# 24 warm-up matmuls instead of 10 ahead of the projections, and ten more ahead of the second batch's transposes

## The diff under test

Ahead of the first transposes 24 instead of 10 matmuls of the identity are issued, into the same bank as before. Ten more are issued between the K projection and the transposes of batch 1, into the bank that batch 0's transposes used. No result is read from either.

```diff
-WARM_UPS = 10
+WARM_UPS = 24
+WAIT_UPS = 10
...
             pe.wait_ge(consts_ready, 4)
-            for n in range(WARM_UPS):
-                nc.tensor.matmul(bank(VP_BANK[0])[:, 0:P], ident[:], ident[:], start=True, stop=True)
+            def stay_awake(bank_free, passes):
+
+                for n in range(passes):
+                    nc.tensor.matmul(bank(bank_free)[:, 0:P], ident[:], ident[:], start=True, stop=True)
+
+            stay_awake(VP_BANK[0], WARM_UPS)
             transpose_x(0, XT_BANK[0])
             project_k(0)
             for c in range(DK):
                 project_q(0, c)
             project_k(1)
+            stay_awake(XT_BANK[0], WAIT_UPS)
             transpose_x(1, XT_BANK[1])
             for b in range(NB):
                 project_v(b)
```

## The computation

```python
def _L0_xattn_ref(tokens, context, Wq, Wk, Wv, Wo, bo):
    Q = _split_heads(tokens @ Wq)
    K = _split_heads(context @ Wk)
    V = _split_heads(context @ Wv)
    scores = jnp.einsum('bhnd,bhmd->bhnm', Q, K) * SCALE
    attn = jax.nn.softmax(scores, axis=-1)
    out = jnp.einsum('bhnm,bhmd->bhnd', attn, V)
    b, h, n, d = out.shape
    out = out.transpose(0, 2, 1, 3).reshape(b, n, h * d)
    return out @ Wo + bo
...
x = x + _L0_xattn_ref(_layernorm(x, axis=-1), ctx_768, ...)
x = x + _L0_ffn_ref(_layernorm(x, axis=-1), ...)   # silu(x wg) * (x wu), then wd; integer weights times 1/127
```

## The kernel as it stood

| what | value |
|---|---|
| time, median of 3 executions | 86.33 us (86.21 to 87.53) |
| time of the profiled execution | 85.87 us |
| its span on the slowest core (core 7) | 84.0 us |
| spans of the other cores | 81.2 to 83.9 us |
| busy on core 7 | TensorE 69.2 us, VectorE 57.3, ScalarE 46.5, GpSimd 42.9 |
| chain that ended last, by engine | GpSimd 30%, TensorE 29%, VectorE 14%, issue 11%, DMA 7%, ScalarE 4% |
| on that chain, by line | sum of squares (L308) 21%, K projections (L740) 3%, Q (L730) 3%, V (L753) 5% |

### One profiled run, no edit

The page is one execution under the profiler, slowest core; times in us unless marked ns, Lnnn a source line. Parts: engine busy times, 40 slices in busy tenths (PEclk is TensorE's granted clock), DMA queues, the critical chain, the costliest instruction groups (busy, mean ns, idle before and its releaser), DMA issues.

```text
span 84.0 us, 1620 instructions; the slowest of 8 cores (81.2 to 84.0 us)
## 1 busy us (share of the span) xinstructions
PE 69.2 (82%) x597; PEld 42.2 (50%) x597; DVE 57.3 (68%) x119; ACT 46.5 (55%) x88; POOL 42.9 (51%) x53
## 2 busy tenths in 40 slices
PE   2990269990999997999999999994899999999920
PEld 2980224740545432343434543651678877888600
DVE  4847693359804899889889997173777795286630
ACT  4304751153225598989989989937334547445500
POOL 5962458049960500069999999998003466200000
PEclk9999999999569999999999999999999999999996
DMA  0889710139919999600000000000000000012012
GB/s 2 176 251 261 260 49 0 31 99 181 124 9 124 184 220 243 158 9 0 12 0 0 4 0 8 0 0 0 0 4 8 0 0 0 0 62 70 0 62 70
DMA packets 5049, 5.63 MB, mean 67 GB/s; under 512 B 624, under 2 KB 4336, under 8 KB 5040
## 3 DMA queue, kind: packets, MB, share of 16 engines
q1 hardware_dynamic: 3376, 3.74, 17.2%
q0 software_dynamic: 1440, 1.44, 11.3%
q10 hardware_dynamic: 224, 0.33, 1.8%
HBM read 4.59 MB, written 0.52 MB: 61 GB/s over the span
## 4 chain that ended last, share of the span: by engine, by line
POOL 30%; PE 29%; DVE 14%; issue 11%; DMA 7%; ACT 4%; DVEq 0%; POOLq 0%
POOL w_sq L308 21%; PE banks L923 9%; DMA x<-in_x 7%; PE banks L937 5%; PE banks L753 5%; DVE xn L394 4%; POOL x L294 3%; PE banks L730 3%; PE banks L740 3%; POOL rstd L282 3%; DVE xn L401 2%; DVE wk_h L374 2%; DVE stats L378 1%; POOL wo_l L287 1%; PE banks L719 1%
## 5 line engine op out<-in xcount | busy, mean ns | idle before, releaser
L445 DVE TENSOR_REDUCE neg_max<-banks 128x2 f16<-128x512 f32 x32 | 20.9, 693 | 4.7 <-PE banks L774 4.5
L623 ACT ACTIVATE probs<-banks 128x1024 f32<-128x1024 f32 x16 | 16.4, 1024 | 0.0
L774 PE MATMUL banks<-k_stack,q_stack 64*128 64x256 f16 x64 | 12.1, 274 | 0.9 <-DVE neg_max L445 0.8
L808 PE MATMUL banks<-q_aug,k_stack 64*128 64x256 f16 x64 | 12.1, 274 | 0.2 <-ACT q_aug L617 0.2
L308 POOL TENSOR_TENSOR w_sq<-w_sq 128x1536 f32<-128x1536 f32 (+2 forms) x4 | 9.7, 2432 | 0.3
L923 PE MATMUL banks<-xt_h,w 128*128 128x256 f16 x48 | 9.2, 273 | 0.1
L923 PE MATMUL banks<-xt_l,w 128*128 128x256 f16 x48 | 9.2, 273 | 0.0
L846 PE MATMUL banks<-probs,v_pad 128*32 128x256 f32 x128 | 9.0, 387 | 0.0
L308 POOL TENSOR_TENSOR w_sq<-w 128x1536 f32<-128x1536 f16 x3 | 8.2, 2747 | 0.2
L649 ACT ACTIVATE probs<-banks 128x256 f32<-128x256 f32 x12 | 4.6, 380 | 5.8 <-PE banks L923 5.3
L365 POOL TENSOR_TENSOR probs<-probs 128x256 f16<-128x256 f32 x6 | 4.0, 676 | 7.2 <-ACT probs L653 7.2
(11 more groups left out here) (108 smaller groups left out, 140.1 us busy)
## 6 DMA issues: line engine op xcount, KB each, us to landing
x<-in_x SPq DMA_DIRECT2D x2, 256.0 KB, 6.9
wvo_raw<-in_wvo SPq DMA_DIRECT2D x1, 512.0 KB, 8.7
k_stack<-k_h SPq DMA_DIRECT2D x8, 64.0 KB, 2.8
out<-x SPq DMA_DIRECT2D x4, 128.0 KB, 2.1
w<-in_wg POOLq DMA_DIRECT2D x1, 384.0 KB, 7.4
w<-in_wu POOLq DMA_DIRECT2D x1, 384.0 KB, 10.3
w<-in_wd POOLq DMA_DIRECT2D x1, 384.0 KB, 12.5
q_stack<-q_h SPq DMA_DIRECT2D x5, 64.0 KB, 4.1
```

What stands on the lines that cost most here:

```text
L445: nc.vector.tensor_reduce(neg_max[s % NEG_MAXES][:, :, HALF * e], bank(MAX_BANK[e]).rearrange("q (h k) -> q h k", h=NT), AXX, ALU.max, neg ...
L623: nc.scalar.activation(probs[b][:, p].rearrange("k e j q -> k e (j q)"), banks[:, first:first + 2, :], ACT.Exp).then_inc(pair_exp, 1)
L774: last = nc.tensor.matmul(bank(MAX_BANK[e])[:, N * h:N * (h + 1)], q_stack[b][half(e), p, P * h:P * (h + 1)], k_stack[b][half(e), p, :], s ...
L808: last = nc.tensor.matmul(bank(SCORE_BANK[s % 2] + e)[:, N * k:N * (k + 1)], k_stack[b][half(e), p, P * k:P * (k + 1)], q_aug[s % AUGS][ha ...
```

## Measured

Run time went up by 3.1%.

The changed kernel takes 89.44 us (median of 4 runs, 89.35 to 89.75), the kernel before 86.93 us on the same chip (4 runs, 86.21 to 87.79). The ratio is 1.0308, with a 95% interval of 1.0248 to 1.0369: slower. Everything read from a trace comes from one profiled execution of each kernel. The profiled execution's slowest core is now core 5, with a span of 87.7 us; the others have 82.5 to 86.6 us.

A forecast was written before the change was run, and what follows sets the result against it. TensorE was taken to set the path to the first query projection, and GpSimd's loads and sum of squares, moving with Q, to release the feed-forward: 86.3 - 2.6, with 0.1 us from the transposes, gives 83.6 us, range 82.5 to 85.4.

The forecast's parts named there:

- The clock rises inside the warm-ups: TensorE, ahead of the first transposes: clock rises during the 24 warm-ups, which end between 9 and 10.5 us.
- K and Q take 1.35 us each: TensorE's first projections: 1.35 us each instead of 2.63 and 2.69, so Q is ready 2.6 us earlier.
- V falls from 4.12 to about 2.1 us: V projections: ten passes fit the idle time before the second transposes; the loop starts over 4 us earlier.
- The GpSimd chain: Weight and bias loads after Q's high part, then sum of squares releasing the feed-forward: moves only with Q, 2.6 us.
- The way to the other side: TensorE clock stays low or falls again: transposes 2.8 us late, V delayed 2 us, about 88.5 us; slower by over 2% 0.05.
- the forecast 2.6 us: Whole kernel: Q's earlier finish moves GpSimd's chain and takes 2.6 us off the 86.3 us time.

## Afterwards

### Why the prediction was wrong

Forecast were 83.6 us (range 82.5 to 85.4) and a 72% chance of faster by over 2%; measured were 89.44 us against 86.93 us, a ratio of 1.031 (1.025 to 1.037).

The main cause: the change turned the order of two DMA issues. In the profiled execution of the kernel before, SyncE issued the DMA that stacks the low part of batch 0's queries for the scores (64 KB) ahead of GpSimd's loads of the feed-forward weights (1.2 MB), on every core. The changed kernel issues it behind the first of these loads on seven of eight cores, by 0.2 to 0.9 us. It then lands 7.7 us after its issue on the slowest core, instead of 2.6 us on the one core that kept the order, and TensorE waits for it, 2.2 to 5.4 us on those seven. The packets show what the order decides: behind the first weight load SyncE's queue pauses for 1.0 to 4.6 us, on every core of both kernels, and only where the low queries led were their packets through by then. What makes it pause was not tested. Holding the loads back by one microsecond, with all the added matmuls in place, ended the waits and brought 86.05 us, a ratio to the kernel before of 0.997 (0.991 to 1.004). Moving the loads forward in the kernel before, with no matmul added, made the waits appear on all eight cores and gave 1.042 (1.024 to 1.060).

The steps of the prediction, in short:

- The clock rises inside the warm-ups, which end between 9 and 10.5 us. Right: on the slowest core they end at 10.19 us, and on all eight the granted clock rose inside them, at 4.8 to 7.8 us. The Trainium skill, "TensorE: Matmul & The Clock Gate", "Part 1: The HAM clock gate", says that the clock is set by how busy TensorE has been recently; the transposes behind the warm-ups, in 0.66 instead of 1.12 us, agree.
- K and Q take 1.35 us each, so Q is ready 2.6 us earlier. Right in kind, too large in size. On six cores the two together take 2.98 to 3.07 us, against 5.3 us on the slowest core before. On cores 1 and 7 the clock fell again, at 11.6 and 12.8 us, came back at 15.1 and 16.2 us, and they took 4.4 and 4.5 us. In the kernel before three of the other cores had needed only 4.0 to 4.6 us. The first weight load, which starts from Q, starts 1.55 us earlier in the mean of the eight cores (19.05 against 20.60 us).
- V falls from 4.12 to about 2.1 us, so the loop over the heads starts over 4 us earlier. The failed step, in two ways. V was mis-sized: it took 3.08 us (20.33 to 23.41 us) on the slowest core. About half of the matmuls in the 4.12 us had already run at the fast pace. And I let the loop start from V alone. V did end at 23.41 instead of 26.05 us, but the loop also needs the stacked queries, and those I took to be as early as ever. It started 2.59 us later (28.36 against 25.77 us).
- The GpSimd chain (weight and bias loads, then the sum of squares of the weights) moves with Q, by 2.6 us, and sets the end. It moved (bias at 33.51 instead of 36.37 us), and that same move is part of the harm. The loads start from Q, while the stacking issues start from K and run in one queue at about 0.6 us each. So a faster Q brings the loads close to the last of them, and the issues' own lateness, told below, lets the loads pass. The chain itself fell off the path.
- The way to the other side is a clock that stays low, with about 88.5 us. That this is near the measured time is luck. The warm-ups did not end at 12.8 us, as that sum needs, and the ten others cost V nothing. On the slowest core the clock fell only in the wait, at 24.85 us. From the start of the scores to batch 0's last row statistics (VectorE, mean and variance) 32.7 us passed instead of 30.4. So of the 4.9 us by which these statistics came later on the slowest core (61.10 against 56.17 us), 2.6 are the later start and 2.3 a slower loop, which I put down to the clock, at half speed until 35.1 us. 1.5 us of slack toward the squares took up part, and the span grew by 3.7 us (84.0 to 87.7 us).

Why both parts together and neither alone? With 24 warm-ups alone the kernel took 85.97 us against 87.07 us and no core waited: the low queries still led, by 0.1 to 0.2 us on seven cores. With the ten alone they led on all eight cores, by 0.15 to 1.5 us, and the ratio was 0.988 (0.981 to 0.995). With both, SyncE's own issues are also later, by 0.4 to 1.3 us, as the last section tells; with the ten alone three cores were late by about 0.2 us, and with the 24 alone none. Shown is that a lateness of 0.4 us or more occurs with both and not with either; what makes it is only argued.

Nor did the forecast 2.6 us appear once the order was restored: with the loads one microsecond later the time was that of the kernel before within 0.9%. On the slowest cores of the two, the work behind GpSimd's sum of squares then started 1.5 us earlier (56.13 instead of 57.63 us), in spite of the microsecond of the delay itself. But from there to the end it took 1.1 us longer (27.5 instead of 26.4 us). The granted clock of TensorE in that trace shows where. The stretch from 60 to 62 us reads (the third number from the right is the granted clock):

```profile
60.00:61.00 1.00, 1.00 (x7) 0.67 (x6) 0.49 (x2) 0.00 (x0) 0.00 (x0) 0.50 0.00 0
61.00:62.00 1.00, 1.00 (x7) 0.93 (x6) 0.00 (x0) 0.19 (x1) 0.00 (x0) 0.50 0.00 0
```

The kernel before has 1.00 throughout. The loop ends earlier than the squares do, TensorE has more idle time ahead of the feed-forward, and there the clock fell; the first eight gate and up matmuls took 1.71 us instead of 1.05. This fall of the clock, between 56 and 59 us, came on three of the eight cores, and on none in the kernel before. That V's gain brought the longer gap was not tested.

### What to carry to other kernels

Before speeding up an early stage, list the DMAs that start from its result and those that run beside them from another result, and compare their issue times on every core: a small transfer that TensorE needs next must not be overtaken by bulk loads that have time. Here leads of 0.1 to 0.2 us on seven cores were what kept the kernel with 24 warm-ups alone at 86 us, and lags of 0.2 to 0.9 us made 89 us with both. It is worth asking of every such pair what fixes its order.

### What the runs showed of the hardware

A small DMA's landing time hangs on who was first. In the profiled executions of all eight kernels, the second 64 KB transfer of the low queries landed 2.3 to 3.8 us after its issue on the 42 cores where it led the weight loads, and 5.0 to 8.8 us on the 22 cores where it followed the first of them. The smallest lead was 0.1 us and the smallest lag 0.2 us. In the kernel before and the changed one the packets of SyncE's queue pause for 1.0 to 4.6 us behind the first weight load on every core; where the low queries led, their packets were through by then.

Loading of instructions may hold up DMA issues. The page's instruction queue q8 moves six packets, 0.10 MB in all. The DMA view of core 5 of the changed kernel between 15.3 and 15.6 us holds just one packet:

```profile
DMA packets 1, 0.02 MB, mean 55 GB/s; under 512 B 0, under 2 KB 0, under 8 KB 0
...
q8 instruction: 1, 0.02, 19.3%
```

SyncE's issue at 15.53 us took 1.20 us there instead of 0.58. On all eight cores of the changed kernel this packet came between 13.2 and 16.1 us, and a SyncE issue that started from 0.3 us before to 0.4 us after it took 1.0 to 1.9 us. In the three other kernels with both groups of matmuls the packet came between 13.4 and 16.6 us, and the longest of SyncE's first four issues took 0.7 to 1.7 us. With the 24 alone the packet came at 19.0 us or later, behind the low queries' issues, with the ten alone at 21.6 us or later, in the kernel before at 26 us or later. It came ahead of the ten matmuls (16.92 us on core 5), so their running cannot have called for it; their presence in the program can. The Trainium skill, "Advanced Engine Details and Errata", section "ISA Cache", gives the instruction cache a line size of 16 KB, 256 instructions; 0.10 MB in six packets agrees with that size. That the packet causes the long issue is a coincidence seen on eight cores, not an experiment, and whose instructions it holds no run here shows. A long issue does not need a packet either: on the slowest core of the kernel before one took 2.2 us at 23.85 us, with no such packet between 0 and 32 us, but with the weight loads under way. With the loads held back until the low queries were there, SyncE's issues for batch 1's keys took 0.6 us each, and the long one near the packet (0.8 to 1.7 us) stayed.

A float32 matmul against a 128x128 stationary block is hardly cheaper with 4 columns than with 128 at the full clock: ten took 2.40 and 2.50 us. In both cases TensorE's weight loads of the identity were busy for 2.31 us of it.
